# Attention in a macaron block: value products of two heads in 128x64 tiles, softmax sums from sums of two steps

**Profiler page.** How to read it: one execution, slowest core, us unless ns; L and a number is a source line. 1 busy time by engine, 2 the same in 40 slices (tenths; PEclk the granted TensorE clock), 3 DMA queues, 4 the chain that set the end, 5 groups by cost and what they waited for, 6 DMA issues and landing times.

```text
span 2784.5 us, 40671 instructions; the slowest of 8 cores (2764.2 to 2784.5 us)
## 1 busy us (share of the span) xinstructions
PE 2673.6 (96%) x12624; PEld 1121.6 (40%) x12624; DVE 1421.1 (51%) x2085; ACT 1322.8 (48%) x1955; POOL 431.5 (15%) x556
## 2 busy tenths in 40 slices
PE   6999999999999889999998999999999999999998
PEld 3444444444444333333333333333444444444443
DVE  2188557566566456463435553343355345346344
ACT  5163352452451345577873567886342442442440
POOL 2020010010110143222223332222000000000000
PEclk9999999999999999999999999999999999999999
DMA  9995674674664544443255452334742543543641
GB/s 175 197 293 139 170 208 119 182 204 124 193 193 121 174 141 143 132 139 102 86 151 153 148 171 58 107 111 144 242 136 85 163 151 84 161 152 91 204 152 38
DMA packets 240958, 413.38 MB, mean 148 GB/s; under 512 B 110896, under 2 KB 115024, under 8 KB 233584
## 3 DMA queue, kind: packets, MB, share of 16 engines
q1 hardware_dynamic: 201200, 276.90, 33.7%
q0 software_dynamic: 39552, 133.88, 18.1%
HBM read 328.39 MB, written 92.54 MB: 151 GB/s over the span
## 4 chain that ended last, share of the span: by engine, by line
PE 83%; DMA 9%; DVE 3%; issue 2%; ACT 1%; POOL 1%; DVEq 0%; SPq 0%; ACTq 0%; POOLq 0%
PE pw L433 22%; PE pw L951 15%; PE pw L674 13%; PE pw L1398 9%; PE pw L1306 6%; PE pw L1374 5%; PE pw L1325 3%; PE pw L1315 3%; DMA f1ring<-wfcb 3%; PE pw L1000 2%; PE pw L972 2%; PE pw L634 2%; DMA den<-arcp 1%; DMA arb<-den 1%; ACT ae L1467 1%
## 5 line engine op out<-in xcount | busy, mean ns | idle before, releaser
L1467 ACT ACTIVATE ae<-pw,anegc 128x1024 bf16<-128x1024 f32 (+3 forms) x640 | 618.0, 987 | 300.7 <-PE pw L1374 195.7
L951 PE MATMUL pw<-f3lnt,f3wfc 128*128 128x512 bf16 x2048 | 444.6, 379 | 0.1
L674 PE MATMUL pw<-f1lnt,f1ring 128*128 128x512 bf16 x1648 | 362.0, 381 | 16.3 <-DMA f1ring<-wfcb 15.3
L1398 PE MATMUL pw<-ae,av 128*65 128x512 bf16 (+3 forms) x1280 | 344.7, 359 | 13.5 <-DVE ae L1607 13.3
L1022 ACT ACTIVATE f3r<-pw 128x512 f32<-128x512 f32 x256 | 152.9, 597 | 352.9 <-PE pw L951 352.5
L951 PEld LDWEIGHTS pw<-f3lnt,f3wfc 128*128 128x128 bf16 x2048 | 200.3, 98 | 242.0 <-issue 0.6
L703 ACT ACTIVATE f1r<-pw 128x512 f32<-128x512 f32 x256 | 152.9, 597 | 295.2 <-PE pw L674 267.3
L1306 PE MATMUL pw<-alnt,awqk 128*128 128x512 bf16 x1024 | 270.5, 384 | 15.1 <-DMA awqk<-wkb 4.5
L674 PEld LDWEIGHTS pw<-f1lnt,f1ring 128*128 128x128 bf16 x1648 | 161.2, 98 | 215.4 <-issue 25.3
L1374 PE MATMUL pw<-aq,ak 64*128 64x512 bf16 (+3 forms) x1280 | 230.1, 356 | 5.3 <-ACT ae L1467 3.5
L705 ACT ACTIVATE f1h<-f1r 128x512 bf16<-128x512 f32 x256 | 161.1, 629 | 23.8 <-ACT f1r L703 0.4
(11 more groups left out here) (154 smaller groups left out, 2989.6 us busy)
## 6 DMA issues: line engine op xcount, KB each, us to landing
f3wfc<-wfcb SPq DMA_DIRECT2D x112, 512.0 KB, 4.2
f1ring<-wfcb SPq DMA_DIRECT2D x192, 256.0 KB, 5.6
x<-f1xr POOLq DMA_DIRECT2D x32, 512.0 KB, 6.8
awqk<-wqb SPq DMA_DIRECT2D x64, 256.0 KB, 2.8
awqk<-wkb SPq DMA_DIRECT2D x64, 256.0 KB, 2.7
awb<-wvb SPq DMA_DIRECT2D x16, 1024.0 KB, 7.1
ax<-x SPq DMA_DIRECT2D x32, 512.0 KB, 4.1
arb<-den POOLq DMA_DIRECT2D x64, 256.0 KB, 3.8
```

What stands on the lines that cost most here:

```text
L674: x = pe.matmul(PB[fk % 4], w, lnt1(i)[:, dk * TOK:(dk + 1) * TOK], start=dk == 0, stop=dk == 7)
L951: x = pe.matmul(PB[fk % 4], w, t["lnt"][:, dk * TOK:(dk + 1) * TOK], start=dk == 0, stop=dk == 7)
L1398: x = pe.matmul(PB[4 + hh][0:65, u0:512], vt[:, (sc % 4) * 1040 + (2 * p + hh) * 65:(sc % 4) * 1040 + (2 * p + hh + 1) * 65], ae[n % 4][:, ...
L1467: a.activation(c3(ae[n % 4], 2)[:, :, u0:512], c3(PW[n % 2], 2)[:, :, u0:512], AF.Exp, bias=a_negc[w % 2][:, p:p + 1], scale=0.125).then_i ...
```

**Starting point.**

| what | value |
|---|---|
| time, median of 3 runs | 2802.96 us (2801.29 to 2803.66) |
| span of the profiled execution, slowest core | 2784.5 us (cores: 2764.2 to 2784.5); no time of its own is kept beside it |
| PE (TensorE) busy, whole span | 2673.6 us, 96% |
| value products, L1398 | x1280, 344.7 us busy, 13.5 us idle before them |
| score products, L1374 | x1280, 230.1 us busy |
| ACT (ScalarE) exponentials, L1467 | x640, 618.0 us busy, mean 987 ns |
| 955 to 1915 us (attention): PE, ACT, DVE (VectorE), POOL (GpSimd) busy | 909.71, 644.75, 453.06, 271.70 us of 960 |
| 955 to 1915 us: granted TensorE clock | 0.98 |

**Reference program.**

```python
# x: (16, 2048, 1024); 16 heads of 64; FFN width 4096
x = x + 0.5 * ffn(layernorm(x))
h = layernorm(x)
q, k, v = h @ W_q + b_q, h @ W_k + b_k, h @ W_v + b_v      # per head
scores  = where(causal, q @ k.T / 8, -inf)
x = x + softmax(scores) @ v @ W_o.T + b_o
x = x + 0.5 * ffn(layernorm(x))
# ffn(z): y = square(relu(z @ W_fc.T)) @ W_proj.T, then the mean of five spike steps of y
```

**Change tried.** The value products of two heads are issued with 64 columns of weights each, at column positions 0 and 64 of the array, and write the two halves of one PSUM bank. The sums of the exponentials come from products with 64 columns of ones, again for two heads side by side, in a second bank: in a diagonal step from the step's own exponentials, in the others once for two steps, from a bf16 sum that VectorE makes of both steps' exponentials (`pair_sum`). The results then have 128 partitions, GpSimd scales both heads in one instruction, and the sums and their reciprocals move in two DMAs each where it was one. The values lie without the column of ones. The planner's figures for a step (`pe_us`, `plan`) are changed; the projections go through a helper (`product`) that issues the same matmul as before.

```diff
 def pe_us(w, s):
     i = step_of(w, s)[1]
-    cols = {2: 0, 3: 512 + 384}.get(i, 512 - step_of(w, (s - 2) % steps_of(w))[3])
-    return 0.12 + (512 - step_of(w, (s + 1) % steps_of(w))[3]) / 2400 + 2 * cols / 2400
+    _, j, _, u0 = step_of(w, (s - 2) % steps_of(w))
+    cols = {2: 0, 3: 2 * (512 + 384)}.get(i, 2 * (512 - u0) if j < 4 else 512 * (1 + j % 2))
+    return 0.31 + (512 - step_of(w, (s + 1) % steps_of(w))[3]) / 2400 + cols / 2400
...
+def pairs_of():      # PAIRS[n]: how many pair sums steps 0 to n need (one at each odd i >= 4)
...
 # plan(): VectorE's room left in a step
-        left -= 0.4 * (i < 4) + 1.25 * (i == 1) + 0.75 * sum(...)
+        left -= 0.4 * (i < 4) + 1.25 * (i == 1) + 0.72 * (i >= 4 and i % 2) + 0.75 * sum(...)
...
 # attend()
             for hh in range(2):
-                x = pe.matmul(PB[4 + hh][0:65, u0:512],
-                              vt[:, (sc % 4) * 1040 + (2 * p + hh) * 65:(sc % 4) * 1040 + (2 * p + hh + 1) * 65],
-                              ae[n % 4][:, hh * 512 + u0:(hh + 1) * 512], start=i == 0, stop=last)
+                c = (sc % 4) * 1024 + (2 * p + hh) * 64
+                x = pe.matmul(PB[4][64 * hh:64 * hh + 64, u0:512], vt[:, c:c + 64],
+                              ae[n % 4][:, hh * 512 + u0:(hh + 1) * 512], start=i == 0, stop=last,
+                              tile_position=(0, 64 * hh))
+            if i < 4:
+                for hh in range(2):
+                    x = pe.matmul(PB[5][64 * hh:64 * hh + 64, u0:512], ones(),
+                                  ae[n % 4][:, hh * 512 + u0:(hh + 1) * 512], start=i == 0, stop=last,
+                                  tile_position=(0, 64 * hh))
             x.then_inc(AS["av_done"], 1)
+            if i >= 4 and i % 2:
+                k = PAIRS[n] - 1
+                pe.wait_ge(AS["es_made"], k + 1)
+                for hh in range(2):
+                    x = pe.matmul(PB[5][64 * hh:64 * hh + 64, :], ones(), aes[k % 2][:, hh * 512:(hh + 1) * 512],
+                                  start=False, stop=last, tile_position=(0, 64 * hh))
+                x.then_inc(AS["es_used"], 1)
...
 # ScalarE, before the exponentials of step n
                 if n >= 4:
                     a.wait_ge(AS["av_done"], n - 3)
+                    if PAIRS[n - 3 - n % 2]:
+                        a.wait_ge(AS["es_made"], PAIRS[n - 3 - n % 2])
...
 # VectorE
-            v.tensor_copy(au[n % 2][0:65, :], PW[2][0:65, :]).then_inc(AS["u_out"], 1)
+            v.tensor_copy(au[n % 2][:], PW[2][:]).then_inc(AS["u_out"], 1)
+
+        def pair_sum(n):
+            k = PAIRS[n] - 1
+            v.wait_ge(AS["e_done"], n + 1)
+            if k >= 2:
+                v.wait_ge(AS["es_used"], k - 1)
+            v.tensor_tensor(aes[k % 2][:], ae[(n - 1) % 4][:], ae[n % 4][:], OP.add).then_inc(AS["es_made"], 1)
...
+                if i >= 4 and i % 2:
+                    pair_sum(n)
...
 # GpSimd, times()
-            for hh in range(2):
-                g.tensor_tensor(att_of(w)[hh * 64:hh * 64 + 64, p * TOK:(p + 1) * TOK],
-                                au[n % 2][0:64, hh * 512:(hh + 1) * 512], arb[n % 2][:, hh * 512:(hh + 1) * 512],
-                                OP.mult).then_inc(AS["att"], 1)
+            g.tensor_tensor(att_of(w)[:, p * TOK:(p + 1) * TOK], au[n % 2][:, 0:512], arb[n % 2][:], OP.mult
+                            ).then_inc(AS["att"], 1)
```

More of the change, by code:

```diff
@@ L129 @@
 NSTEP = STEP0[NT]
+def pairs_of():
+    n, out = 0, []
+    for w in range(NT):
+        for s in range(steps_of(w)):
+            i = step_of(w, s)[1]
+            n += i >= 4 and i % 2
+            out.append(n)
+    return out
+PAIRS = pairs_of()
 ENDS = [[] for _ in range(NSTEP + 1)]
@@ L169, in plan @@
         left = max(act_us(u0), pe_us(w, n - STEP0[w]) + 0.22 * (UPTO[w][n - STEP0[w]] - (UPTO[w][n - STEP0[w] - 1] if n > STEP0[w] else 0)))
-        left -= 0.4 * (i < 4) + 1.25 * (i == 1) + 0.75 * sum(not BY_ACT[k] for k in (ENDS[n - 1] if n else []))
+        left -= 0.4 * (i < 4) + 1.25 * (i == 1) + 0.72 * (i >= 4 and i % 2) + 0.75 * sum(not BY_ACT[k] for k in (ENDS[n - 1] if n else []))
         first = True
@@ L308, in build_nc @@
         au = [sb(ph, f"au{i}", [128, 1024], F32) for i in range(2)]
-        arb = [sb(ph, f"arb{i}", [64, 1024], F32) for i in range(2)]
+        arb = [sb(ph, f"arb{i}", [128, 512], F32) for i in range(2)]
+        aes = [sb(ph, f"aes{i}", [128, 1024], BF16) for i in range(2)]
         ax = [sb(ph, f"ax{i}", [128, D], F32) for i in range(3)]
@@ L351, in build_nc @@
     FS = [ffn_sems("f1"), ffn_sems("f3")]
-    LS = [{n: sem(f"ln{k}{n}") for n in ("var", "ln", "rstd", "out")} for k in range(3)]
+    LS = [{n: sem(f"ln{k}{n}") for n in ("var", "rstd", "out")} for k in range(3)]
     identb_in, turn_mm, turn_out = sem("identb_in"), sem("turn_mm"), sem("turn_out")
@@ L361, in build_nc @@
     AS = {n: sem("a_" + n) for n in (
-        "lnt_in0", "lnt_in1", "v_ones", "bo_in", "bvrep", "f_psum", "f_out", "f_act", "sq",
+        "lnt_in0", "lnt_in1", "es_made", "es_used", "bo_in", "set_up", "f_psum", "f_out", "f_act", "sq",
         "prod", "prod_ln", "prod_sqrt", "negc", "s_psum", "e_done", "e_mask", "av_done", "u_out", "den_in", "rcp",
@@ L397, in ln_rstd @@
         a.wait_ge(LS[k]["var"], n + 1)
-        a.activation(r, s_mv[:, 2 * (n % 8) + 1:2 * (n % 8) + 2], AF.Ln, bias=c_eps[:, 0:1]).then_inc(LS[k]["ln"], 1)
-        a.wait_ge(LS[k]["ln"], n + 1)
+        a.activation(r, s_mv[:, 2 * (n % 8) + 1:2 * (n % 8) + 2], AF.Ln, bias=c_eps[:, 0:1]).then_inc(LS[k]["rstd"], 1)
+        a.wait_ge(LS[k]["rstd"], 2 * n + 1)
         a.activation(r, r, AF.Exp, scale=-0.5).then_inc(LS[k]["rstd"], 1)
     def ln_apply(v, k, n, x, xn):
-        v.wait_ge(LS[k]["rstd"], n + 1)
+        v.wait_ge(LS[k]["rstd"], 2 * n + 2)
         v.tensor_scalar(xn[:], x[:], s_mv[:, 2 * (n % 8):2 * (n % 8) + 1], s_rs[:, n % 8:n % 8 + 1],
@@ L803, in apply1 @@
             xn_free(n)
-            v.wait_ge(LS[1]["rstd"], n + 1)
+            v.wait_ge(LS[1]["rstd"], 2 * n + 2)
             for b, x in enumerate(halves(n)):
@@ L1281, in xr_all_out, with ones @@
             e.wait_ge(f["xr_out"][i], 16 * len(range(i, NBLK, 3)))
+    def ones():
+        return av[0][:, 4096:4160]
     def att_of(t):
@@ L1287, in fill_pe, with product @@
     def fill_pe(pe, w):
+        def product(ps, left, right, first, last):
+            return pe.matmul(ps, left, right, start=first, stop=last)
         for i in range(G0[w], G0[w + 1]):
@@ L1305, in fill_pe @@
                 for dk in range(8):
-                    x = pe.matmul(ps, awqk[s % 3][:, dk * 128:(dk + 1) * 128], alnt[t % 2][:, dk * TOK:(dk + 1) * TOK],
-                                  start=dk == 0, stop=dk == 7)
+                    x = product(ps, awqk[s % 3][:, dk * 128:(dk + 1) * 128], alnt[t % 2][:, dk * TOK:(dk + 1) * TOK],
+                                dk == 0, dk == 7)
                     if dk < 7:
@@ L1314, in fill_pe @@
                 for dk in range(8):
-                    x = pe.matmul(ps, alnt[t % 2][:, dk * TOK + a * 128:dk * TOK + (a + 1) * 128],
-                                  awb[s % 3][:, dk * 512:(dk + 1) * 512], start=dk == 0, stop=dk == 7)
+                    x = product(ps, alnt[t % 2][:, dk * TOK + a * 128:dk * TOK + (a + 1) * 128],
+                                awb[s % 3][:, dk * 512:(dk + 1) * 512], dk == 0, dk == 7)
                     if dk < 7:
@@ L1322, in fill_pe @@
                     pe.wait_ge(wb_in[s % 3], 16 * (s // 3 + 1))
-                    pe.wait_ge(AS["att"], 16 * (a // 4 + 1))
+                    pe.wait_ge(AS["att"], 8 * (a // 4 + 1))
                 for p in range(8):
-                    x = pe.matmul(ps, att_of(a // 4)[:, p * TOK + a % 4 * 128:p * TOK + (a % 4 + 1) * 128],
-                                  awb[s % 3][:, p * 512:(p + 1) * 512], start=p == 0, stop=p == 7)
+                    x = product(ps, att_of(a // 4)[:, p * TOK + a % 4 * 128:p * TOK + (a % 4 + 1) * 128],
+                                awb[s % 3][:, p * 512:(p + 1) * 512], p == 0, p == 7)
                     if p < 7:
@@ L1332, in fill_pe @@
                 if b == 0:
-                    pe.wait_ge(AS["bvrep"], 8)
+                    pe.wait_ge(AS["set_up"], 8)
                 for p in range(8):
-                    x = pe.matmul(ps, axn[:, p * 128:(p + 1) * 128], awb[s % 3][:, p * 512:(p + 1) * 512],
-                                  start=p == 0, stop=p == 7)
+                    x = product(ps, axn[:, p * 128:(p + 1) * 128], awb[s % 3][:, p * 512:(p + 1) * 512],
+                                p == 0, p == 7)
                     if p < 7:
@@ L1387, in attend @@
                 if n == 0:
-                    pe.wait_ge(AS["v_ones"], 1)
+                    pe.wait_ge(AS["set_up"], 9)
                     pe.wait_ge(FS[0]["m_read"], 8 * (NT - 1))
@@ L1539, in group @@
             elif kind == "v":
```

(42 more changed lines are left out.)

**Forecast.** The prediction took TensorE to set the pace in the attention stage. Its terms, -41 + 52 + 5 + 8 = +24 us, about +20 us after some absorption, on 2803 us gave 2822 us, range 2788 to 2848 us.

**After the run.** New time over old: 1.0038, so close to no change.

| | before | after |
|---|---|---|
| time, median of 20 runs each | 2801.81 us | 2812.52 us |
| ratio of after to before, 95% interval | | 1.0038 (1.0024 to 1.0052) |
| profiled execution, its own time | | 2816.23 us |
| its span, slowest core | 2784.5 us (core 0) | 2814.7 us (core 4) |
| first to last value product, mean of eight cores | 959.6 us | 973.9 us |

The account below looks back on a forecast made before the run.

Parts of the forecast that it names:

- The pace is TensorE's.: Attention stage: TensorE sets the pace, 1.31 us per full step; the exponential takes 1.11 us and waits for scores.
- some absorption: Where ScalarE is nearly the limit, part of the +24 us is absorbed, leaving about +20 us.
- A gain of 41 us from 192 passes: Full attention steps: two heads share one value pass; net of sum passes, 192 x 0.21 = 41 us less.
- A loss of 52 us from 576 returns at 0.09 us: Going from column positions back to a projection: 0.13 us against 0.03 us today, 576 x 0.09 = 52 us more.
- 5 us for weights that can't hide: Short diagonal passes: weights of the sum pass cannot hide, an estimated 5 us more.
- 8 us of new waits on VectorE's sums: Last sum pass waits on VectorE's additions, which stand behind copies: an estimated 8 us of new TensorE waits.
- The way to a faster kernel: Returns to projections cost no more than today, loads slipping under the last pass: 2775 us; faster by over 0.2%: 0.22.

**Why the prediction was right, and where its terms were off.**

**The outcome.** The kernel became slower by 0.38%, 10.7 us; the forecast was slower, 2822 us, in a range from 2788 to 2848 us; measured were 2812.5 us. The main cause, outright: the value products at column positions force TensorE to change its form before each projection that follows (a return), and some 500 returns cost 40 us, as much as the 192 spared passes bring (a pass is one stretch of columns that one product, or two side by side, stream through the array). A return costs 0.094 us more than before where nothing but the form was changed; in the changed kernel it is 0.096 us behind a pass of values and 0.072 us behind a pass of sums, where 0.024 us were lost between values and sums already. What is then left over, first passes behind a change and waits, is the loss.

Three runs show it. With the kernel before changed in nothing but that form (64 columns of weights at column position 0, as many columns streamed, the sums left out) the time rose by 1.49%, 42 us. With the two heads side by side and the sums made by TensorE in every step, so as many columns in all as before, it was 1.57% above before. And when the projections took the same form, so that nothing had to change on the way back, the changed kernel's loss of 0.38% turned into a gain of 0.84% over before.

The traces also show what the return consists of. Before, the projections' first weights were loaded 214 ns ahead of the projection, under the last value product. In each kernel with column positions and whole projections they are loaded 4 ns ahead, and with the projections in the same form 214 ns ahead again. The load takes 98 ns, about the 94 ns that a return costs. That the one is the reason for the other is not shown by itself, but no kernel here had one without the other.

The Trainium skill, page TensorEngine Tiling (Array Packing), section Tiling Modes, says that changing the tiling mode drains TensorE. The traces agree that the change costs time: 0.46 us from values to projections became 0.56 us when only the form changed.

**The pace is TensorE's.** Right. Exponentials kept their 0.986 us and 620 us in all, and each change of TensorE's work showed up in the stage, the time from the first to the last value product: 43.6 us more for the form, 43.7 us less for the projections in the same form. The 4 us that the prediction took off for some absorption were right in kind: with the form alone 52 us of returns made TensorE's waits 7 us shorter.

**A gain of 41 us from 192 passes,** since two heads share one. Right: a sum pass is worth 0.216 us from start to start, 192 make 41.5 us. Of these, 29.4 us were seen between the kernel with sums in every step and the changed one. Most of the other 12 us are 7.2 us of waits and 2.9 us of clock.

**A loss of 52 us from 576 returns at 0.09 us.** The mechanism was right and the number of returns was too large. 501 lead to a projection in the trace of before (503 after), 14 to products of squares and other small ones, and the others straight to scores, where the form changed already. The price was close: 0.339 us for one pass less 0.216 us is 0.123 us after a value pass, 0.099 us after a sum pass, against 0.027 us before. With 175 and 328 of them that is 16.8 + 23.6 = 40 us.

**5 us for weights that can't hide** in the sum passes of short diagonal steps. Too small, and not only in short passes. The second pass behind a change of form starts 0.240 us after the first in full steps also, 0.024 us late, in 222 of 254 steps: 5 us. In the diagonal ones with 384, 256 and 128 queries it is some 0.025 us, about 150 times: 4 us. Together 9 us. A second term was not foreseen at all: the first projection behind a return takes 0.226 us where it took 0.216 us, 503 times, another 5 us.

**8 us of new waits on VectorE's sums.** The place was wrong: TensorE waits 0.6 us on those sums. On core 0 it waits longer on other results of VectorE, 18.1 us for 13.3 us on masks and 13.4 us for 7.0 us on squares, while the wait of the squares' products on an eviction, 8.9 us, is gone. Over all cores the waits grew by 3 to 5 us. Without any sums by VectorE they were 5.5 us shorter (the stage 7.8 us, at least 2 us of which belong to the clock), and with the old planner's figures, sums and all, 5.0 us shorter. So the term was about 5 us, and it belongs to the order of VectorE's and TensorE's work as much as to the sums.

**The sum.** -41.5 + 40 + 9 + 5 and 3 to 5 for the waits is +16 to +18 us; taken gap by gap it is +20 us. The stage grew by 14.4 us, since 23.0 us of it for 31.1 us ran at the 1.2 GHz level, worth 4 to 6 us that no term of the forecast held. The forecast was +24 us ahead of its discount and +20 us with it. So its total was right because its errors had opposite signs, 12 us too many for the returns and 9 us too few for the first passes, and that part is luck. The miss of 9 us in the time is in part this clock; the rest can't be laid to one term.

**The way to a faster kernel,** that weight loads slip under the last pass so that a return is free, does not happen: 0.339 us is the median of the returns behind a value pass, on core 0 as on core 1, with the load 4 ns ahead. That the size given for it, 2775 us, is near what the kernel with projections in the same form shows, 0.9916 of before or 2778 us, rests on another kernel, in which the loads do slip under the last pass.

**Not settled:** whether the planner's new figures cost the 5 us of waits. With the old ones the kernel was still 0.53% slower than before, so they are not the main cause, but the two plans were compared by one time of the changed kernel, and why a larger part of the stage ran at the higher clock. Values side by side in diagonal steps alone, or in full steps alone, were not tried.

**What to carry to other kernels.**

Price a change of the array's form like a matmul: here about 0.1 us, near half of a 512-column pass, on each way between 64-row scores, column positions and whole-array products. By these prices halved passes pay only if several follow in one form; where single passes alternate with other work, give the other work the same form first, which costs it nothing here (two whole products and two pairs of half products both took 0.53 us with the change to scores). To see the price in a trace, look whether the weight load of the next product begins under the pass before it. Read passes from start to start: the busy time of the value products fell by 104 us while the stage grew by 14 us. And compare the time at each level of the clock before a difference of a few us is laid to a change: here it hid 4 to 6 us of a loss of 20 us.

**What the runs showed of the hardware.**

- A form of 128x64 used by one product alone, at column position 0 and with nothing beside it, already costs the return, 0.094 us, and the first projection behind it takes 0.226 us where it took 0.216 us.
- Weights for a whole-array product are loaded 214 ns ahead of it behind products of 65 columns in the whole array, and 4 ns ahead behind products at column positions. Between products at column positions it is 214 ns again.
- Two products at column positions 0 and 64 over 512 columns each take 0.216 us together, as one product in the whole array, also in a stream of them.
- The other changes of form cost about 0.1 us too: scores to values 0.320 us for a 0.216 us pass in every kernel here, whether 65 columns in the whole array or 64 at a position followed, and a whole projection to scores 0.312 us for a 0.216 us pass.
- The pass that follows the first behind a change to column positions starts 0.24 us after it; later ones 0.216 us apart.
